# Image 0's norm, projection, q, k and values laid under image 1's scan from tile 28 on, and image 1's same chain laid into the first pairs of image 0's attention

## The chip, the cores and the metric

The kernel runs on the 8 cores of one Trainium2 chip. The batch has 16 images; each core computes two of them (image 0 and image 1 below) with the same program and without talking to the others. The metric is the device time in microseconds of the slowest core.

## The reference, cut to what matters

```
x = x + L0(gn(x))      # "Mamba" layer
x = x + L1(gn(x))      # neighbourhood attention layer

L0: per image, 3 branches (as it is, flipped left-right, flipped up-down):
    h   = conv3x3(x)                       # 96 -> 32 channels, 32x32 positions
    xn  = layernorm(h)
    y   = scan over 1024 positions: h[t] = exp(dt*A)*h[t-1] + dt*x*B;  y = h.C
    out = (y + D*xc) * silu(z) @ out_w + skip*xn
    concat of the 3 branches -> layernorm(96) -> proj (96x96)
L1: q, k, v = gn(x) @ w;  3 branches (window 3, 5, 7; dilation 1, 2, 3), 2 heads of 16
    attention of every position over its window, bias, softmax, times v -> proj
```

Image 0 and image 1 are independent. Within one image the layer L1 needs all of L0: its group norm is over the whole output of the projection.

## The kernel before, in words

**The scan.** The scan of one image and branch (a unit U; 3 units for each of 2 images, UNITS = 6) is cut into 8 tiles of 128 rows (8 channels by 16 states) by 1024 positions. That gives 48 tiles, T = 8U + t. Image 0 owns tiles 0 to 23, image 1 tiles 24 to 47. One tile takes these steps:

- TensorE, "decay" (L928): broadcasts dt from `stack` into one of two PSUM areas `dt_ps`; ScalarE takes the exp in place (`tile` on ACT, L1061, 128x1024).
- TensorE, "input" (L916): broadcasts dt*x into the single area `dx_ps`; it waits until VectorE has read that of the tile before.
- VectorE, "tile" (L1387): dx_ps times B into `hs`; VectorE, "scan" (L1394): the recurrence over the 1024 positions.
- GpSimd (L1498): `hs` times C; TensorE, "sum" (L945): adds two tiles into y_ps, five tiles behind; VectorE, "gate" (L1405): times silu(z), once per unit.

VectorE runs tile(T), scan(T-1), tile(T+1), scan(T), and so on.

**The chain behind the scan.** For an image, in this order: out (TensorE L956, VectorE L1411), center (TensorE L961, ScalarE square), var2 (TensorE L965, ScalarE Ln and Exp), proj (TensorE L968, VectorE L1418, then the residual sum on GpSimd or VectorE, L674), astats (VectorE L1270, L1273), agmean and agvar (TensorE L972, L976, VectorE L1258 to L1263, ScalarE), ascale (VectorE L1266), order (the normed image is written as `xg`, on ScalarE, GpSimd and VectorE, L692), qk (TensorE L982, ScalarE), and then q (f = 0) and k (f = 1) are each split in three bf16 parts: ahi (ScalarE), arest (GpSimd for q, VectorE for k, L702), amid (ScalarE), alo (GpSimd for q, VectorE for k, L706). SyncE stores each part to memory (L809) and loads it back in the layout of the scores (`qk_load`, L817, 12 DMAs for an image, into `qk_st` for image 0 and into `hs` for image 1). "values" (TensorE L991, 16 to 32 short matmuls a branch) makes v; ScalarE reads it ("value").

**The attention.** 25 pairs for an image (PAIRS), each a block of queries of one branch and both heads: score (TensorE L1007), bias, sum and minimum (VectorE L1438), exp with its sum (ScalarE), reciprocal (VectorE L1445), product (GpSimd L1525), four pairs later transpose (TensorE L1025) and its copy (VectorE L666 or ScalarE), and every third pair pv (TensorE L1048).

**What sets the order.** Nothing is reordered by a tool. `schedule()` writes a list of work items for each engine (`WORK`), and each engine runs its own list front to back, waiting on semaphores. `at(slot, items, lag)` puts items behind the work of a tile or a pair: on TensorE at that slot, on the other engines `lag` slots later (1 unless written). On TensorE the items of slot T stand between input(T+1) and decay(T+1). `slot(U, t)` is tile 8U + t, `pair(I, p)` the slot of pair p of image I.

**The front bank.** All results of the chain go through one PSUM bank, `fronts[0]` (512 columns): TensorE may write the next result only after the reader of the one before has read it (`front_free`). A few items have another bank (`bank_of`): before the change the values of image 0 use bank 2, which is a part of the scan's PSUM, and so wait for its last tile (`u_done`, L989).

The first score of image 0 waits for its 12 loads and for scan 46; the first score of image 1 waits for its own 12 loads (L999).

Of the kernel before, what the change touches and what calls it, by code (L numbers as in the profile page):

```python
# [33 lines left out]
TAPS = 4  # L34
# [98 lines left out]
def schedule():  # L133
# [76 lines left out]
    def slot(U, t):  # L210
        return TILES * U + t

    for t, h in ((0, 0), (2, 1)):
        at(slot(4, t), ("out", 0, h))
    for t, name, h in ((3, "center", 0), (4, "center", 1), (5, "var2", 0), (6, "var2", 1)):
        at(slot(4, t), (name, 0, h), lag=0)
    for t, h in ((6, 0), (7, 1)):
        at(slot(4, t), ("proj", 0, h))
    at(slot(5, 0), ("astats", 0), lag=0)
    at(slot(5, 1), ("agmean", 0), ("zero", 0), lag=0)  # L220
    at(slot(5, 2), ("agvar", 0), ("ascale", 0), lag=0)
# [25 lines left out]
    put(("scan", UNITS - 1, TILES - 1))  # L247
# [3 lines left out]
    def pair(I, p):  # L251
        return NTILES + 1 + PAIRS * I + p


    last = UNITS - 1
    fill = values(0, 4)
# [3 lines left out]
    for name in ("center", "var2"):  # L260
        put((name, 1, 0), (name, 1, 1), *fill.pop(0))
    put(("proj", 1, 0), ("proj", 1, 1), ("astats", 1))
    put(*fill.pop(0), *fill.pop(0))
    for n, steps in enumerate(fill):
        at(pair(0, n), *steps)


    at(pair(0, 0), ("agmean", 1))
    at(pair(0, 1), ("agvar", 1))
    at(pair(0, 3), ("ascale", 1), lag=0)  # L270
    for n, items in enumerate(([("order", 1, 0)], [("order", 1, 1)], [])):
        at(pair(0, 3 + n), *items, ("order", 1, 2, n), lag=0)
# [1354 lines left out]
```

## Time and profile before

| | |
|---|---|
| median of three runs | 441.56 us (433.98 to 443.07) |
| profiled execution, its own time | 437.43 us |
| its span on the slowest core (core 7) | 435.6 us |
| spans of the 8 cores | 420.6 to 435.6 us |
| end of the scan (last product of VectorE, L1398) | 324.16 us |
| first pair of image 0 on VectorE | 344.38 us |
| first score of image 1 | 390.39 us |

The times are from the start of the span. Busy time of an engine is the time in which it executes; an idle time is shown in brackets with the engine and line that ended it. TensorE's clock is given as the granted share of 2.4 GHz, so 0.5 is 1.2 GHz. `hs`, `stack`, `parts`, `early` (which holds `xg` and q and k in its second use) are buffers of the kernel, and a name of a buffer is often that of an earlier owner of the same memory.

### The profile page before, as it was taken

How to read it: one execution, taken by the hardware profiler on the slowest of the kernel's cores; microseconds unless marked ns; L12 is line 12 of the kernel's file. 1: busy time of each engine (PE TensorE's matmuls, PEld its weight loads, DVE VectorE, ACT ScalarE, POOL GpSimd, SP SyncE). 2: the span in 40 equal slices, each digit the busy share in tenths (PEclk: the TensorE clock that was granted, in tenths of full speed). 3: DMA queues.
4: the chain of work that ended last, by engine and by line, in shares of the span. 5: the costliest groups of instructions: out<-in, count | busy, mean ns of one | idle time of the engine just before them, and what ended most of it. 6: DMA issues, size and time to landing. Idle time of an engine off the chain costs nothing.

```text
span 435.6 us, 4707 instructions; the slowest of 8 cores (420.6 to 435.6 us)
## 1 busy us (share of the span) xinstructions
PE 281.9 (65%) x1466; PEld 111.5 (26%) x1466; DVE 298.5 (69%) x536; ACT 211.0 (48%) x446; POOL 192.2 (44%) x150
## 2 busy tenths in 40 slices
PE   2899000293599656647668649735679579957984
PEld 2433000021122101101101102211115545855562
DVE  3314000044399899999999998999984476848784
ACT  1126000084165955735834725424265388857692
POOL 2000000610087549648648647747674136434460
PEclk9999655598556869979868878975599659988899
DMA  6001285707216334143204202400028401960101
GB/s 176 1 1 7 18 237 132 111 11 137 82 43 138 45 57 123 54 84 87 61 12 101 69 1 62 118 0 2 0 54 191 82 2 38 184 108 1 38 2 38
DMA packets 29313, 29.48 MB, mean 68 GB/s; under 512 B 14809, under 2 KB 21721, under 8 KB 29289
## 3 DMA queue, kind: packets, MB, share of 16 engines
q1 hardware_dynamic: 29145, 28.79, 30.4%
q10 hardware_dynamic: 144, 0.39, 0.3%
q8 instruction: 12, 0.20, 0.2%
q14 instruction: 12, 0.10, 0.1%
HBM read 15.26 MB, written 6.05 MB: 49 GB/s over the span
## 4 chain that ended last, share of the span: by engine, by line
PE 27%; DVE 25%; issue 24%; DMA 13%; ACT 6%; SPq 2%; POOL 1%; ACTq 0%; DVEq 0%
DVE hs L1394 8%; DVE hs L1387 6%; PE psum L869 6%; DMA parts_scratch<-parts 5%; DMA stack<-part 3%; DVE arena L1362 3%; PE psum L916 2%; PE psum L1025 2%; PE psum L928 2%; PE psum L945 2%; PE psum L1048 2%; PE psum L982 2%; DMA wts<-in_weights 2%; PE psum L890 2%; DVE stack L1438 1%
## 5 line engine op out<-in xcount | busy, mean ns | idle before, releaser
L1498 POOL TENSOR_TENSOR hs<-hs,arena 128x1024 f32<-128x1024 f32 x47 | 117.7, 2504 | 100.8 <-DVE hs L1394 100.3
L1394 DVE TENSOR_TENSOR_SCAN hs<-psum,hs 128x1024 f32<-128x1024 f32 x48 | 109.3, 2279 | 1.2 <-ACT psum L1061 1.2
L1061 ACT ACTIVATE psum<-psum,a_col 128x1024 f32<-128x1024 f32 x48 | 52.0, 1084 | 87.3 <-PE psum L928 87.1
L1387 DVE TENSOR_TENSOR hs<-psum,arena 128x1024 f32<-128x1024 f32 x48 | 58.2, 1213 | 13.7 <-PE psum L916 13.6
L916 PE MATMUL psum<-stack,pick_dt 96*128 96x512 bf16 x96 | 37.2, 478 | 35.6 <-DVE hs L1387 24.4
L1525 POOL TENSOR_TENSOR stack<-stack,rden 128x384 f32<-128x384 f32 (+4 forms) x50 | 35.2, 707 | 47.6 <-DVE rden L1445 47.5
L928 PE MATMUL psum<-stack,pick_dt 96*128 96x512 bf16 x96 | 36.8, 473 | 27.8 <-DVE hs L1394 27.7
L1061 ACT ACTIVATE stack<-stack,mx 128x192 f32<-128x192 f32 (+4 forms) x100 | 41.2, 414 | 16.2 <-DVE mx L1438 16.0
L1357 DVE SCALAR_TENSOR_TENSOR arena<-arena 128x512 f32<-128x512 f32 x6 | 4.0, 675 | 53.1 <-ACT arena L1061 53.1
L1480 POOL TENSOR_TENSOR bias<-hs,bias 128x192 f32<-128x192 f32 x6 | 3.4, 587 | 76.6 <-DMA hs<-plane_scratch 76.6
L1438 DVE CUSTOM_DVE_ANT_0 stack<-psum,bias 128x192 f32<-128x192 f32 (+4 forms) x100 | 27.2, 307 | 13.5 <-PE psum L1007 12.8
L869 PE MATMUL psum<-early 96*96 96x512 f32 x72 | 34.8, 629 | 2.1 <-DVE early L1327 2.1
L945 PE MATMUL psum<-hs,consts 128*32 128x512 f32 x192 | 34.8, 787 | 1.8 <-DVE hs L1398 0.9
L890 PE MATMUL psum<-xn,in_xw 128*64 128x512 f32 x24 | 8.6, 820 | 41.4 <-issue 41.4
L1025 PE MATMUL psum<-consts,stack 128*96 128x128 f32 (+4 forms) x164 | 29.5, 301 | 2.2 <-POOL stack L1525 0.7
L916 PEld LDWEIGHTS psum<-stack,pick_dt 96*128 96x128 bf16 x96 | 7.0, 106 | 78.2 <-DVE hs L1387 38.3
L1061 ACT ACTIVATE xz<-psum,wts 128x512 f32<-128x512 f32 x6 | 4.1, 675 | 44.8 <-PE psum L890 44.8
L666 DVE COPY xz<-psum 96x512 f32<-96x512 f32 (+1 forms) x32 | 21.8, 680 | 4.7 <-PE psum L1025 4.3
L928 PEld LDWEIGHTS psum<-stack,pick_dt 96*128 96x128 bf16 x96 | 7.0, 105 | 66.8 <-DVE hs L1394 46.8
L1061 ACT ACTIVATE part<-arena 128x512 bf16<-128x512 f32 x24 | 14.6, 624 | 13.8 <-DVE arena L1369 8.9
L1025 PEld LDWEIGHTS psum<-consts,stack 128*96 128x96 f32 (+4 forms) x164 | 19.7, 145 | 4.2 <-POOL stack L1525 2.4
L1061 ACT ACTIVATION_READ_ACCUMULATOR stack<-stack,mx 128x1 f32 (+3 forms) x100 | 18.8, 188 | 0.0
(148 smaller groups left out, 485.6 us busy)
## 6 DMA issues: line engine op xcount, KB each, us to landing
arena<-bc_scratch SPq DMA_DIRECT2D x12, 512.0 KB
stack<-part SPq DMA_DIRECT2D x24, 192.0 KB, 3.4
xn<-xseq SPq DMA_DIRECT2D x6, 512.0 KB, 7.5
parts_scratch<-parts SPq DMA_DIRECT2D x12, 192.0 KB, 4.9
qk_st<-parts_scratch SPq DMA_DIRECT2D x12, 192.0 KB, 5.1
hs<-parts_scratch SPq DMA_DIRECT2D x12, 192.0 KB, 5.6
xin<-in_x SPq DMA_DIRECT2D x2, 384.0 KB, 6.7
bc_scratch<-bc_raw SPq DMA_DIRECT2D x6, 128.0 KB
```

The source lines that it names most:

```text
L666: return op(pt[0:n, ring(I, p), 0:cols], pt_ps[0:n, bank(I, p), 0:cols], *func)
L869: i = nc.tensor.matmul(conv_ps[I][h][0:C, :], conv_w[:, tap, :], xpad[:, I, y0 + h * H // 2:y0 + (h + 1) * H // 2, x0:x0 + W], start=tap = ...
L916: i = nc.tensor.matmul(dx_ps[:, columns(h)], pick_dt[:, t // 2, :], stack[:, v, 1, 2 * h + t % 2, :], start=True, stop=True)
L928: i = nc.tensor.matmul(dt_ps[T % 2][:, columns(h)], pick_dt[:, t // 2, :], stack[:, U % 2, 0, 2 * h + t % 2, :], start=True, stop=True)
L945: i = nc.tensor.matmul(y_ps[o:o + CB, :], sum_states[:, m, :], hs[:, (U * TILES + 2 * m + g) % RING, columns(h)], start=m == 0, stop=m == ...
L1025: m = nc.tensor.transpose(pt_ps[0:nk, bank(I, p), o:o + nq], sc[0:nq, ring(I, p), h, at:at + nk], ident[0:nq, 0:nq])
L1061: return nc.scalar.activation(out, in_, func, **k)
L1387: tt(hs[:, T % RING, :], dx_ps, bc[:, v, 0, :], ALU.mult).then_inc(u_done, 1)
L1394: nc.vector.tensor_tensor_scan(state, dt_ps[T % 2], state, 0.0, ALU.mult, ALU.add).then_inc(scan_done, 1)
L1438: nc.vector.tensor_tensor_reduce(sc[0:nq, r, h, 0:nk], s_ps[0:nq, bank(I, p), h * SEG:h * SEG + nk], bias(br, i, h), -1.0, 3e38, ALU.add, ...
L1498: tt(state, state, bc[:, v, 1, :], ALU.mult).then_inc(hc_done, 1)
L1525: tt(e, e, rden[0:nq, r, :].rearrange("p (h o) -> p h o", o=1).to_broadcast([nq, HEADS, nk]), ALU.mult).then_inc(norm_done, 1)
```

## The change

The order of the work is changed, and with it two small rules.

- Image 0: out moves from tiles 32 and 34 to 28 and 30, center, var2 and proj from 35 to 39 to 32 to 36, the statistics and the norm from 40 to 42 to 37 to 39, order from 43 and 44 to 39 and 40. The four qk items, of which three stood in tiles 45 to 47 and one behind the scan, stand two and two in tiles 41 and 42. The split into parts, its stores and loads, and all values, which stood behind the scan, stand in tiles 42 to 47.
- Image 1: the chain from the last sum to astats, which ran in one piece between the scan and the attention, is laid into pairs 0 to 6 of image 0's attention. What follows it there comes later: agmean at pair 6 (was 0), order at 9 to 11 (was 3 to 5), qk at 11 to 14 (was 6 to 12), the parts from 13 on (was 9), the last load at 19 (was 17).
- The values of image 0 use the common bank 0, and no longer wait for the scan's last tile. Two thirds of the third branch's order of image 1 run on GpSimd instead of VectorE.

The core of the diff:

```diff
-    for t, h in ((0, 0), (2, 1)):
-        at(slot(4, t), ("out", 0, h))
...
-    at(slot(5, 5), ("qk", 0, 0, 0))
-    at(slot(5, 6), ("qk", 0, 0, 1))
-    at(slot(5, 7), ("ahi", 0, 0), lag=0)
-    at(slot(5, 7), ("qk", 0, 1, 0))
+    at(slot(3, 4), ("out", 0, 0))
+    at(slot(3, 6), ("out", 0, 1))
...
+    at(slot(4, 2), ("var2", 0, 0), lag=0)
+    at(slot(4, 2), ("var2", 0, 1))
...
+    at(slot(5, 1), ("qk", 0, 0, 0), ("qk", 0, 0, 1), lag=0)
+    at(slot(5, 2), ("qk", 0, 1, 0), ("qk", 0, 1, 1), ("ahi", 0, 0), ("arest", 0, 0), lag=0)
+    at(slot(5, 3), ("ahi", 0, 1), ("arest", 0, 1), ("amid", 0, 0), ("qk_load", 0, 0, 0), ("qk_load", 0, 1, 0), lag=0)
+    at(slot(5, 4), ("amid", 0, 1), ("alo", 0, 0), ("alo", 0, 1), lag=0)
...
-    put(("sum", last, TAPS - 2), ("qk", 0, 1, 1), ("sum", last, TAPS - 1), ("gate", last), ("qk_load", 0, 0, 0),
...
+    at(pair(0, 0), ("sum", last, TAPS - 1))
+    at(pair(0, 1), ("gate", last), ("zero", 1), lag=0)
+    at(pair(0, 1), ("out", 1, 0), ("out", 1, 1))
...
-    if item[0] in ("value", "values") and item[1] == 0:
-        return 2
...
-                return item[1] == 0 and item[3] < 2
+                return item[3] < 2
...
-
-                        pe.wait_ge(u_done, NTILES)
```

TensorE, tiles 45 to 47 before (L928 decay, L916 input, L945 sum, L982 qk; one qk item is x3, and `early` holds the normed image):

```order
L945 MATMUL psum<-hs,consts 32x512 x4
L916 MATMUL psum<-stack,pick_dt 128x512 x2
L982 MATMUL psum<-early,wts 32x512 x3
L928 MATMUL psum<-stack,pick_dt 128x512 x2
L951 MATMUL psum<-xz,d_diag 128x512
L916 MATMUL psum<-stack,pick_dt 128x512 x2
L982 MATMUL psum<-early,wts 32x512 x3
```

TensorE, tiles 41 to 43 now (one or two lines lower in the file: L927 decay, L915 input, L944 sum, L981 qk, L988 values):

```order
L915 MATMUL psum<-stack,pick_dt 128x512 x2
L981 MATMUL psum<-early,wts 32x512 x6
L927 MATMUL psum<-stack,pick_dt 128x512 x2
L915 MATMUL psum<-stack,pick_dt 128x512 x2
L981 MATMUL psum<-early,wts 32x512 x6
L988 MATMUL psum<-wts,early 96x32 x8
L927 MATMUL psum<-stack,pick_dt 128x512 x2
L944 MATMUL psum<-hs,consts 32x512 x4
L915 MATMUL psum<-stack,pick_dt 128x512 x2
L988 MATMUL psum<-wts,early 96x32 x8
```

Each tile of the scan had at most one qk item ahead of the next decay; tiles 41 and 42 now have two, the second with values behind them.

VectorE, the end of the scan and what followed before (L1398 is the last product, L702 and L706 are arest and alo of k, L1411 out, L1418 proj, L674 to L1273 the residual and the statistics of image 1):

```order
L1394 SCALAR_TENSOR_TENSOR hs<-psum,hs 128x1024 x2
L1398 TENSOR_TENSOR hs<-hs,arena 128x1024
L1405 TENSOR_TENSOR yg<-psum,xz 128x512
L702 TENSOR_TENSOR sq<-early,parts 96x1024
L1411 SCALAR_TENSOR_TENSOR ys<-xseq,wts,psum 96x512 x2
L706 TENSOR_TENSOR parts<-sq,parts 96x1024
L1418 TENSOR_TENSOR ys<-psum,sq 96x512 x2
L674 TENSOR_TENSOR xin<-ys,xin 96x512
```

VectorE, tiles 42 to 47 and the first pair now (L1384 tile, L1391 scan, L701 and L705 arest and alo of k, L1395 the last product, L1435 a pair):

```order
L1391 SCALAR_TENSOR_TENSOR hs<-psum,hs 128x1024
L701 TENSOR_TENSOR sq<-early,parts 96x1024
L1384 TENSOR_TENSOR hs<-psum,arena 128x1024
L1391 SCALAR_TENSOR_TENSOR hs<-psum,hs 128x1024
L1402 TENSOR_TENSOR yg<-psum,xz 128x512
L705 TENSOR_TENSOR parts<-sq,parts 96x1024
L1384 TENSOR_TENSOR hs<-psum,arena 128x1024
```

Both steps of k stand between scans now; behind the last product the first pair follows at once.

SyncE, image 1's parts before (L809 a store of a part, L817 its loads):

```order
L809 DMA parts_scratch<-parts 96x1024 x3
L817 DMA hs<-parts_scratch 16x6x1024 x3
L809 DMA parts_scratch<-parts 96x1024
L817 DMA hs<-parts_scratch 16x6x1024 x2
L809 DMA parts_scratch<-parts 96x1024
L817 DMA hs<-parts_scratch 16x6x1024 x4
L809 DMA parts_scratch<-parts 96x1024
L817 DMA hs<-parts_scratch 16x6x1024 x3
```

SyncE, image 1's parts now (L808 a store, L816 its loads):

```order
L808 DMA parts_scratch<-parts 96x1024
L816 DMA hs<-parts_scratch 16x6x1024 x3
L808 DMA parts_scratch<-parts 96x1024 x3
L816 DMA hs<-parts_scratch 16x6x1024 x5
L808 DMA parts_scratch<-parts 96x1024
L816 DMA hs<-parts_scratch 16x6x1024
L808 DMA parts_scratch<-parts 96x1024
L816 DMA hs<-parts_scratch 16x6x1024 x3
```

The first loads now stand directly behind the first store, for whose landing they wait, and ahead of the stores of the other parts.

## Rows read from the trace of the kernel before

**Rows 1.** The page, chain that ended last: share of the span by engine
```profile
PE 27%; DVE 25%; issue 24%; DMA 13%; ACT 6%; SPq 2%; POOL 1%; ACTq 0%; DVEq 0%
```
**Rows 2.** Windows: us, busy PE, PEld, DVE, ACT, POOL, clock, DMA share, GB/s
```profile
219.00:281.00 62.00, 44.24 (x156) 8.95 (x152) 60.06 (x44) 31.05 (x40) 39.59 (x19) 0.82 0.25 64
281.00:324.16 43.16, 26.14 (x102) 5.97 (x102) 41.87 (x33) 15.98 (x21) 27.49 (x20) 0.72 0.02 5
324.16:344.40 20.24, 13.92 (x101) 8.22 (x101) 8.74 (x13) 7.83 (x11) 6.59 (x6) 0.90 0.81 166
344.40:391.00 46.60, 38.19 (x368) 28.94 (x367) 30.95 (x158) 36.15 (x132) 21.41 (x26) 0.79 0.41 77
```
**Rows 3.** Timeline of VectorE, end of scan to first pair: start, us, instruction [idle before]
```profile
322.84 1.32 DVE L1398 TENSOR_TENSOR hs<-hs,arena 128x1024 f32<-128x1024 f32 x1
...
326.04 1.21 DVE L702 TENSOR_TENSOR sq<-early,parts 96x1024 f32<-96x1024 f32 x1
...
328.90 1.63 DVE L706 TENSOR_TENSOR parts<-sq,parts 96x1024 bf16<-96x1024 f32 x1
...
339.57 0.20 DVE L1273 BATCH_NORM_AGGREGATE small<-bst 96x2 f32<-96x12 f32 x1
344.38 0.36 DVE L1438 CUSTOM_DVE_ANT_0 stack<-psum,bias 128x192 f32<-128x192 f32 x1 [4.60 <-PE psum L1007]
```
**Rows 4.** Chain of waits, 324 to 346: image 0's last stores and loads
```profile
331.56 4.95 DMA parts_scratch<-parts
...
337.83 5.96 DMA qk_st<-parts_scratch
```
**Rows 5.** Timeline of VectorE, ascale of image 1
```profile
349.47 0.14 DVE L1266 SCALAR_TENSOR_TENSOR small<-small 96x1 f32<-96x1 f32 x1
```
**Rows 6.** Chain of waits, 363 to 391: image 1's parts up to its first score
```profile
363.70 1.06 ACT parts L1061
...
372.14 5.88 DMA parts_scratch<-parts
...
378.38 0.43 SPq L817
...
379.79 6.83 DMA parts_scratch<-parts
...
386.64 3.71 DMA hs<-parts_scratch
...
390.39 0.50 PE psum L1007 x2
```
**Rows 7.** The page, costliest groups: tile and scan on VectorE
```profile
L1394 DVE TENSOR_TENSOR_SCAN hs<-psum,hs 128x1024 f32<-128x1024 f32 x48 | 109.3, 2279 | 1.2 <-ACT psum L1061 1.2
L1387 DVE TENSOR_TENSOR hs<-psum,arena 128x1024 f32<-128x1024 f32 x48 | 58.2, 1213 | 13.7 <-PE psum L916 13.6
```
**Rows 8.** Timeline of TensorE and ScalarE, qk under the scan
```profile
312.21 1.93 PE L982 MATMUL psum<-early,wts 96*32 96x512 f32 x6
317.09 1.06 PE L982 MATMUL psum<-early,wts 96*32 96x512 f32 x6
316.16 0.67 ACT L1061 ACTIVATE early<-psum,q_bias 96x512 f32<-96x512 f32 x1
```
**Rows 9.** Timeline of VectorE and GpSimd, steps between two scans
```profile
229.53 0.67 DVE L713 TENSOR_TENSOR arena<-arena,part 128x512 f32<-128x512 f32 x1
292.97 2.19 DVE L1263 TENSOR_TENSOR small<-small 96x1 f32<-96x1 f32 x1
292.79 2.36 POOL L1498 TENSOR_TENSOR hs<-hs,arena 128x1024 f32<-128x1024 f32 x1 [5.54 <-DVE hs L1394]
```
**Rows 10.** Timeline, tiles 30 to 32
```profile
241.07 0.67 ACT L1061 ACTIVATE xz<-psum,wts 128x512 f32<-128x512 f32 x1
242.37 1.94 PE L945 MATMUL psum<-hs,consts 128*32 128x512 f32 x8
245.21 1.22 DVE L1387 TENSOR_TENSOR hs<-psum,arena 128x1024 f32<-128x1024 f32 x1 [0.56 <-PE psum L916]
```

More of the change, by code:

```diff
@@ L246, in schedule @@
         finish(T)
-    put(("scan", UNITS - 1, TILES - 1))
+    last = UNITS - 1
+    put(("scan", UNITS - 1, TILES - 1), ("sum", last, TAPS - 2))
     finish(NTILES)
[L251 to L256, printed above, removed]
-    put(("sum", last, TAPS - 2), ("qk", 0, 1, 1), ("sum", last, TAPS - 1), ("gate", last), ("qk_load", 0, 0, 0),
-        ("ahi", 0, 1), ("arest", 0, 0), ("arest", 0, 1), ("amid", 0, 0), ("qk_load", 0, 1, 0), ("amid", 0, 1),
-        ("out", 1, 0), ("out", 1, 1), ("alo", 0, 0), ("alo", 0, 1), ("zero", 1), *(("qk_load", 0, f, m) for m in (1, 2) for f in range(2)))
@@ L260, in schedule @@
[L260 to L270, printed above, removed]
+    at(pair(0, 0), ("sum", last, TAPS - 1))
+    at(pair(0, 1), ("gate", last), ("zero", 1), lag=0)
+    at(pair(0, 1), ("out", 1, 0), ("out", 1, 1))
@@ L271, in schedule @@
+    at(pair(0, 2), ("center", 1, 0), ("center", 1, 1))
+    at(pair(0, 3), ("var2", 1, 0), ("var2", 1, 1))
+    at(pair(0, 4), ("proj", 1, 0), ("proj", 1, 1))
+    at(pair(0, 5), ("astats", 1))
+    at(pair(0, 6), ("agmean", 1))
+    at(pair(0, 7), ("agvar", 1))
+    at(pair(0, 9), ("ascale", 1), lag=0)
     for n, items in enumerate(([("order", 1, 0)], [("order", 1, 1)], [])):
-        at(pair(0, 3 + n), *items, ("order", 1, 2, n), lag=0)
+        at(pair(0, 9 + n), *items, ("order", 1, 2, n), lag=0)
@@ L273, in schedule @@
     for n in range(4):
-        at(pair(0, 6 + 2 * n), ("qk", 1, *divmod(n, 2)))
-    for f, first in enumerate((9, 13)):
+        at(pair(0, 11 + n), ("qk", 1, *divmod(n, 2)))
+    for f, first in enumerate((13, 15)):
         for n, name in enumerate(("ahi", "arest", "amid", "alo")):
             at(pair(0, first + n), (name, 1, f), lag=0)
-    for n, f, m in ((12, 0, 0), (13, 0, 1), (15, 1, 0), (15, 0, 2), (17, 1, 1), (17, 1, 2)):
+    for n, f, m in ((14, 0, 0), (16, 0, 1), (16, 1, 0), (17, 0, 2), (18, 1, 1), (19, 1, 2)):
@@ L280, in schedule @@
         at(pair(0, n), ("qk_load", 1, f, m), lag=0)
-    for n, steps in zip((14, 15, 17, 18, 20, 21, 22), values(1, 4)):
+    for n, steps in zip((15, 16, 17, 18, 20, 21, 22), values(1, 4)):
         at(pair(0, n), *steps)
```

23 lines of the change are left out of this document (14 added, 9 removed).

## The prediction

> **What bounds the kernel now.** I read the chain that ended last first, then the busy time by stretch, then the timelines around the two places that the change touches. The chain is spread over TensorE, VectorE, DMA and plain issue time [rows 1]: no single engine bounds the whole span, so each stage must be read by itself.
>
> The stretches show three kinds of stage [rows 2]. Under the scan VectorE is full: 60.06 of 62.00 us busy from 219 to 281, and 41.87 of 43.16 from there to the scan's end. Between scan and attention, 324.16 to 344.40, it is busy for only 8.74 of 20.24 us; DMA is at 0.81. This is the hole that the change wants to close. In the attention of image 0 no engine is full: VectorE 30.95 and ScalarE 36.15 of 46.60 us.
>
> The hole: VectorE's last product ends at 322.84 + 1.32 = 324.16, and I call this point S; the first pair runs at 344.38, and what it waits for is a score [rows 3]. That score waits for the parts of q and k: the last group of stores goes out at 331.56 and the loads land at 337.83 + 5.96 = 343.79 [rows 4].
>
> The second place is the one that decides. Image 1's first score stands at 390.39, directly behind a load [rows 6]. So the attention of image 0 does not set when that of image 1 starts: the chain of image 1 does, out of S through norm, projection, q, k, stores and loads. It takes 390.39 - 324.16 = 66.2 us, and from there to the end of the span it is 435.6 - 390.4 = 45.2 us, which the change leaves alone. The span is S + 66.2 + 45.2. Both of the first two terms change.
>
> **The scan's end, S.** VectorE is full, so each thing that it gains, or waits for, moves S. From tile 28 to 36 the steps out and proj only move to earlier slots; their work is the same. What is new:
>
> 1. arest and alo of k on VectorE, which stood in the hole: 1.21 and 1.63 [rows 3], together 2.8. That is the price in the hole, and both ran there.
> 2. Both read two operands from SBUF while GpSimd forms a product after every scan. One row shows what this can cost: a subtraction-sized step on one column (L1263) took 2.19 us beside GpSimd's 2.36 us product, where a like one (L1266) took 0.14 [rows 5, 9]. Another shows the reverse: L713, right behind a scan, took its 0.67 [rows 9]. For two steps that is 0 to 4.2 us. I take one blocked, 2.1: alo stands behind the gate, so GpSimd has begun by then; arest waits for ScalarE anyway. The Trainium skill (SBUF — State Buffer, "Who interferes with whom") says that a VectorE step with two SBUF inputs and a GpSimd step that reads SBUF exclude each other, and that the one issued first keeps the pair to its end. The two rows agree. By that rule alone both steps would be caught, and the sum would be 2.1 higher.
> 3. Two qk items in a tile, through one bank. One qk takes 1.93 us at half clock or 1.06 at full, and its reader 0.67 [rows 8]; with two hand-offs of 0.1 the next can start 2.8 or 1.9 us later. From the end of tile 41 to ahi(k), which arest on VectorE waits for, TensorE and ScalarE run: input 1.0, qk 1.9, read 0.8, qk 1.9, decay and input 1.2, qk 1.1, read 0.8, qk 1.1, read 0.8, values 0.4, decay 0.6, exp 1.1, ahi 1.1, other hand-offs 0.6: 14.4 us, with the clock rising after the second qk. (0.6, 0.4 and the exp of 1.1 are estimates by the size of these rows.) VectorE in this time has three scans and two tiles, 3 x 2.22 + 2 x 1.16 = 9.0 (the means less their overlap of 0.06 [rows 7]). It waits 5.4. All at full clock 3; all at half clock 9. I take 5.3.
> 4. out of half 1 behind tile 30 waits until ScalarE has read in_x, behind the table load: that is at 241.07 + 0.67 = 241.7. Then out 1.1 to 1.9, decay 1.0, sum 1.94, input 0.9, so tile 32 at 246.7 to 247.5, where it stands at 245.21 with 0.56 of wait already [rows 10]. 1.5 to 2.3; I take 2.
> 5. Two var2 in slot 34, with a read by ScalarE between: by the same sum 0.7 at full and 3.3 at half clock; I take 1.
> 6. Gone: waits of VectorE for TensorE that today's slots cause. Over the whole scan there are 13.7 us in 9 times [rows 7], but in the touched part only 62.00 - 60.06 + 43.16 - 41.87 = 3.2 [rows 2]. Most of these should go: -2.2, between 0 and -3.2.
>
> Sum: 2.8 + 2.1 + 5.3 + 2 + 1 - 2.2 = +11.0. All low ends: 2.8 + 0 + 3 + 1.5 + 0.7 - 3.2 = 4.8; all high ends: 2.8 + 4.2 + 9 + 2.3 + 3.3 = 21.6. The new S is at 335.2. The values' matmuls, which move into tiles 42 to 47, I cost at nothing beyond point 3: TensorE has some 10 us free in the last 43, and behind tile 44 no one waits for them before VectorE's next tile; without that cover each group is a stall of under 1 us.
>
> Is the first score ready by then? alo of k ends about 13.8 us ahead of S (three tiles, four scans, the product). From the last stores to the landed loads it was 343.79 - 331.56 = 12.2 [rows 4], and SyncE may be held 1 or 2 us by the loads ahead. So the hole closes, to within a us.
>
> **The chain of image 1, from S to its first score.** Before: S to ascale, at 349.47 + 0.14 = 349.6, is 25.4; ascale to ahi(q), at 363.70 + 1.06 = 364.8, is 15.2; from there to 390.4 it is 25.6. Sum 66.2 [rows 3, 5, 6]. After:
>
> - S to ascale. The bare chain took from 324.16 to the statistics at 339.77, 15.6, less the two steps of k in between (2.8): 12.8. From the first pair to ascale it is 349.6 - 344.4 = 5.2. What goes is the wait for the loads between them. What comes is a pair's work ahead of each step: VectorE has 30.95 / 25 = 1.24 us a pair and ScalarE 36.15 / 25 = 1.45 [rows 2], at four and two steps; 0 to 7.9, and since the engines idle in part, I take 3.3. Together 21.3.
> - ascale to ahi(q): six pair slots took 15.2, 2.5 each; now it is four slots, 9 to 13. 4 x 2.5 = 10, at least 4 x 46.6 / 25 = 7.5, at most the 15.2.
> - ahi(q) to the first score. SyncE is a queue, and the loads of the first part now stand in it right behind its store. A store takes 5.9 to land, a load's issue 0.43, the last store 6.8, the last load 3.7 [rows 6]. So: 5.9 for the store, 1.3 for three loads, and only then the three stores that were long ready; the first lands 5.9 later, five loads issue 2.1, a store and a load 0.8, then the last store 6.8 and the last load 3.7: 26.5. With stores of 4.95 and loads of 5.96 [rows 4] it is between 23 and 29.
>
> Sum: 21.3 + 10 + 26.5 = 57.8, so -8.4. The low ends make 48.5, the high ends 70. 25 pairs would be through earlier, some 50 us behind S, so TensorE waits for image 1's loads longer than now (4 us).
>
> **The sum.** 435.6 + 11.0 - 8.4 = 438.2 of span, and with the 1.8 us between span and own time of the profiled execution (437.43) 440.0. The time of the profiled run is 1% below the median of 441.56, inside the runs' own spread (433.98 to 443.07). Some 2% is what this kernel's measurement can tell from no change.
>
> **The rivals.**
>
> Faster: the stalls under the scan are small, since TensorE, with more to do, keeps its full clock. Today the clock is granted at 0.72 in the scan's last stretch against 0.82 before it [rows 2], and it falls where VectorE's long steps leave TensorE idle. If points 3 to 6 come out at their low ends, S moves by 4.8, and if ascale comes at S + 19, the chain is 55.5 and 10.7 shorter: 435.6 + 4.8 - 10.7 + 1.8 = 431.5; with ascale to ahi(q) at 7.5 as well 429. Against it: items of two engines alternate in one bank, and this costs hand-offs at any clock.
>
> Slower: the one front bank. It now carries out, in_x, dt, center, bc, var2 and proj in tiles 28 to 36 and four qk and three groups of values in tiles 41 to 46, and each waits for a reader that is itself behind an exp or a VectorE step. At half clock throughout, points 3, 4 and 5 are 9 + 2.3 + 3.3, and both steps of k are blocked: S moves by 2.8 + 4.2 + 14.6 - 2.2 = 19.4, and the time is 437.4 + 19.4 - 8.4 = 448.4. It decides from 17 us on (8.8, that is 2%, plus the 8.4). For it speaks that VectorE is full and takes nothing back.
>
> The change doesn't close the hole: if the parts of k come 5 us late because of SyncE's order, the first pair waits 5 us, but the chain of image 1 waits with it only behind its first step. At most 445.
>
> The pairs, not image 1's chain, bound the second half: 25 pairs with all of the chain's work among them take over 57.8 us. Now they take 42 us; it would need 0.6 us more in each. Then 441 to 445.
>
> **How the numbers follow.** Forecast, the two moves roughly cancel: 0.45. Faster by over 2%: 0.23. Slower by the bank: 0.13. A hole that stays: 0.07, pairs that bound: 0.12; these two end mostly within 2%, one in four of them above. So faster 0.23, same 0.6, slower 0.17. The likeliest time is 440; the range takes in the faster rival's low end and the slower one's centre, 428 to 449.
>
> **What would show it.** Right: scan's last product ending at 332 to 339; VectorE idle 3 us or more ahead of L701 or of the tile in slots 42 to 44, for TensorE or ScalarE; the first pair within 2 us of the last product; ascale in pair 9 at S + 20 to 23; image 1's first score 55 to 61 us behind S, after a wait on a load that is longer than 4 us. Wrong: S below 331 or above 342, or a first score of image 1 that waits for no load.

## The result, and the profile after

The changed kernel took 461.25 us (median of four, 458.95 to 464.77) against 439.25 of the kernel before (four, 433.98 to 443.07). The ratio is 1.053, with a 95% interval of 1.0455 to 1.0606: slower. The forecast was 440.0, in a range of 428 to 449. The profiled execution took 459.21 us, its slowest core (core 6) 457.1. Any version has executions in which the cores of one die run some per cent longer at a lower clock, so the ratios use the other executions alone, and of e6, c2 and c3 below, whose profiled executions were of the longer kind, the stages are read and not the totals.

How long the stages took, worked out from the rows of VectorE and TensorE on each core (medians over the 8 cores, us; S is the end of the last product, "pair" the first pair of image 0, "score" the first score of image 1):

```
                 tile 28 to S   S to pair   S to score   score to end   tile 28 to end
before               93.3          21.8        67.3          43.5          204.4
after               114.5          -0.1        67.2          45.0          226.3
```

Everything ahead of tile 28 is left out of this table and of all that follow: tile 0 starts anywhere between 101 and 126 us, on different cores and executions of every kernel here, and this says nothing of the change. The two stages that the prediction is about differ far less between the cores (113.6 to 116.4 us under the scan after the change, 91.9 to 94.1 before). The 21.9 us more in the last column agree with the 22.0 between the two medians of the time.

The stretches of the slowest core after, and ahead of them the same stretch of the scan before (columns as in [rows 2]):

```profile
230.11:324.16 94.05, 63.05 (x238) 13.91 (x234) 90.93 (x69) 43.31 (x56) 61.92 (x36) 0.79 0.17 43
```
```profile
230.22:344.95 114.73, 83.82 (x324) 24.17 (x320) 98.13 (x71) 47.71 (x63) 65.56 (x37) 0.69 0.30 64
345.01:412.22 67.21, 53.66 (x379) 34.52 (x378) 35.23 (x161) 39.91 (x135) 26.33 (x36) 0.70 0.30 54
412.22:457.10 44.88, 34.93 (x363) 23.74 (x362) 31.96 (x162) 28.75 (x121) 17.97 (x26) 0.92 0.07 19
```

Tile 28 starts at the same time in both (230.11, 230.22), and S is 20.8 us later. VectorE is 7.2 us busier for two more instructions, and it is idle for 16.6 us where it was for 3.1. The last stretch, from image 1's first score on, is what it was. The chain that ended last has moved from DMA to TensorE (compare [rows 1]):

```profile
PE 32%; DVE 27%; issue 24%; DMA 7%; ACT 6%; POOL 1%; SPq 0%; DVEq 0%; ACTq 0%
```

The waits of VectorE from tile 28 to S (total, times, longest), before and after:

```profile
DVE hs L1387 <- PE psum L916: 2.8, 4, 1.1
```
```profile
DVE hs L1384 <- PE psum L915: 8.5, 4, 3.1
DVE sq L701 <- ACT parts L1058: 7.7, 1, 7.7
```

Each of them in VectorE's timeline after, with the long steps and the end of the stage:

```profile
239.69 1.22 DVE L1384 TENSOR_TENSOR hs<-psum,arena 128x1024 f32<-128x1024 f32 x1 [0.92 <-PE psum L915]
249.71 1.22 DVE L1384 TENSOR_TENSOR hs<-psum,arena 128x1024 f32<-128x1024 f32 x1 [2.48 <-PE psum L915]
271.53 1.23 DVE L1384 TENSOR_TENSOR hs<-psum,arena 128x1024 f32<-128x1024 f32 x1 [3.12 <-PE psum L915]
279.38 3.20 DVE L717 TENSOR_TENSOR part<-arena,part 128x512 bf16<-128x512 f32 x1
298.01 5.68 DVE L691 TENSOR_SCALAR early<-xin,small 96x110 f32<-96x110 f32 x3
312.35 1.23 DVE L1384 TENSOR_TENSOR hs<-psum,arena 128x1024 f32<-128x1024 f32 x1 [2.02 <-PE psum L915]
323.44 1.22 DVE L701 TENSOR_TENSOR sq<-early,parts 96x1024 f32<-96x1024 f32 x1 [7.66 <-ACT parts L1058]
328.49 3.00 DVE L705 TENSOR_TENSOR parts<-sq,parts 96x1024 bf16<-96x1024 f32 x1
343.66 1.29 DVE L1395 TENSOR_TENSOR hs<-hs,arena 128x1024 f32<-128x1024 f32 x1
345.01 0.36 DVE L1435 CUSTOM_DVE_ANT_0 stack<-psum,bias 128x192 f32<-128x192 f32 x1
```

The five waits sum to 16.2. On all eight cores the 2.02 and the 7.66 are the same to 0.01 us. The others vary: on the other seven cores tile 36 waits 0.6 to 2.1 and not 3.1, and waits of about 1 us stand ahead of tile 40, alo of k and tile 46. The largest, 7.66 ahead of arest of k, is explained by TensorE and ScalarE in tiles 41 and 42:

```profile
303.62 1.20 DVE L1384 TENSOR_TENSOR hs<-psum,arena 128x1024 f32<-128x1024 f32 x1
304.88 1.04 PE L915 MATMUL psum<-stack,pick_dt 96*128 96x512 bf16 x2 [3.83 <-DVE hs L1384]
305.85 1.93 PE L981 MATMUL psum<-early,wts 96*32 96x512 f32 x6
308.57 1.93 PE L981 MATMUL psum<-early,wts 96*32 96x512 f32 x6 [0.79 <-ACT early L1058]
312.25 1.93 PE L981 MATMUL psum<-early,wts 96*32 96x512 f32 x6
314.97 1.93 PE L981 MATMUL psum<-early,wts 96*32 96x512 f32 x6 [0.79 <-ACT early L1058]
317.54 1.04 ACT L1058 ACTIVATE parts<-early 96x1024 bf16<-96x1024 f32 x1
317.69 2.77 PE L988 MATMUL psum<-wts,early 96*96 96x32 f32 x16 [0.79 <-ACT early L1058]
320.27 1.04 PE L927 MATMUL psum<-stack,pick_dt 96*128 96x512 bf16 x2
321.35 1.09 ACT L1058 ACTIVATE psum<-psum,a_col 128x1024 f32<-128x1024 f32 x1 [2.77 <-PE psum L927]
322.36 1.04 ACT L1058 ACTIVATE parts<-early 96x1024 bf16<-96x1024 f32 x1
```

From the end of tile 41 (304.82) to that of ahi(k) (323.40) it takes 18.6 us. All four qk run at half clock (1.93 each). The bank is waited for three times, by each second qk and by the values, 0.79 each time. ahi of q (317.54) is through at 318.58, but ahi of k stands behind the exp of tile 43, this behind decay, this behind 16 matmuls of the values, and these behind the last qk. So k's first part comes at 322.36, and VectorE, whose list is fixed, stands before arest(k) with a tile and a scan behind it. The hand-offs of the bank are 2.4 of the 18.6 us; most of the rest is work that stands in line on TensorE.

In the second half the wait for loads is gone. Image 1's first score follows directly on TensorE's own work (the chain of waits):

```profile
402.40 1.85 PE psum L1045 x16
404.25 1.77 PE psum L988 x8
...
406.65 1.36 PE psum L988 x8
...
410.37 1.85 PE psum L1045 x16
412.22 0.45 PE psum L1004 x2
```

Before, a load of 3.71 us stood directly ahead of it [rows 6]. Now the last load had landed at 408.87, 3.3 us ahead of that score.

### The profile page after: what moved, and what is told of

Read it like the earlier page. It is cut to its first block, busy times and chain, and to the rows that moved or that the text cites. A ratio compares the mean times of both kernels' runs of the same rounds, so it can differ in the third digit from the quotient of the medians.

```text
span 457.1 us, 4701 instructions; the slowest of 8 cores (441.3 to 457.1 us)
## 1 busy us (share of the span) xinstructions
PE 301.7 (66%) x1466; PEld 119.0 (26%) x1466; DVE 300.9 (66%) x530; ACT 211.0 (46%) x446; POOL 194.2 (42%) x156
## 4 chain that ended last, share of the span: by engine, by line
PE 32%; DVE 27%; issue 24%; DMA 7%; ACT 6%; POOL 1%; SPq 0%; DVEq 0%; ACTq 0%
DVE hs L1391 9%; PE psum L868 6%; DVE hs L1384 6%; PE psum L1022 3%; PE psum L981 3%; DMA stack<-part 3%; PE psum L988 3%; PE psum L1045 2%; DVE arena L1359 2%; PE psum L944 2%; PE psum L927 2%; PE psum L915 2%; PE psum L1004 2%; DMA qk_st<-parts_scratch 2%; DVE stack L1435 2%
## 5 line engine op out<-in xcount | busy, mean ns | idle before, releaser
L1391 DVE TENSOR_TENSOR_SCAN hs<-psum,hs 128x1024 f32<-128x1024 f32 x48 | 109.2, 2277 | 0.0
L1384 DVE TENSOR_TENSOR hs<-psum,arena 128x1024 f32<-128x1024 f32 x48 | 58.1, 1210 | 18.2 <-PE psum L915 18.1
L915 PE MATMUL psum<-stack,pick_dt 96*128 96x512 bf16 x96 | 36.9, 475 | 30.1 <-DVE hs L1384 18.9
L927 PE MATMUL psum<-stack,pick_dt 96*128 96x512 bf16 x96 | 37.5, 482 | 22.2 <-DVE hs L1391 22.2
L944 PE MATMUL psum<-hs,consts 128*32 128x512 f32 x192 | 36.4, 841 | 0.5 <-ACT sq L1058 0.4
L665 DVE COPY xz<-psum 96x512 f32<-96x512 f32 (+1 forms) x32 | 21.9, 684 | 20.7 <-PE psum L1022 20.4
L1435 DVE CUSTOM_DVE_ANT_0 stack<-psum,bias 128x192 f32<-128x192 f32 (+4 forms) x100 | 27.2, 309 | 9.1 <-PE psum L1004 7.8
L1022 PE MATMUL psum<-consts,stack 128*96 128x128 f32 (+4 forms) x164 | 31.0, 312 | 1.8 <-POOL stack L1522 0.7
L915 PEld LDWEIGHTS psum<-stack,pick_dt 96*128 96x128 bf16 x96 | 7.1, 105 | 73.1 <-DVE hs L1384 32.4
L988 PE MATMUL psum<-wts,early 96*80 96x32 f32 (+4 forms) x164 | 21.3, 291 | 5.9 <-ACT xseq L1058 2.0
L988 PEld LDWEIGHTS psum<-wts,early 96*80 96x80 f32 (+4 forms) x164 | 20.9, 217 | 11.1 <-ACT early L1058 3.7
L927 PEld LDWEIGHTS psum<-stack,pick_dt 96*128 96x128 bf16 x96 | 7.9, 115 | 59.7 <-DVE hs L1391 39.1
L1022 PEld LDWEIGHTS psum<-consts,stack 128*96 128x96 f32 (+4 forms) x164 | 20.8, 152 | 3.8 <-POOL stack L1522 2.4
```

The source lines that it names most:

```text
L915: i = nc.tensor.matmul(dx_ps[:, columns(h)], pick_dt[:, t // 2, :], stack[:, v, 1, 2 * h + t % 2, :], start=True, stop=True)
L927: i = nc.tensor.matmul(dt_ps[T % 2][:, columns(h)], pick_dt[:, t // 2, :], stack[:, U % 2, 0, 2 * h + t % 2, :], start=True, stop=True)
L944: i = nc.tensor.matmul(y_ps[o:o + CB, :], sum_states[:, m, :], hs[:, (U * TILES + 2 * m + g) % RING, columns(h)], start=m == 0, stop=m == ...
L988: m = nc.tensor.matmul(front[0:nk, index * CB:(index + 1) * CB], positions(xg[:, br, :], br, i, c), v_w[:, br, :], start=True, stop=True)
L1022: m = nc.tensor.transpose(pt_ps[0:nk, bank(I, p), o:o + nq], sc[0:nq, ring(I, p), h, at:at + nk], ident[0:nq, 0:nq])
L1384: tt(hs[:, T % RING, :], dx_ps, bc[:, v, 0, :], ALU.mult).then_inc(u_done, 1)
```

## The experiments

Theory A: each item laid under the full VectorE costs its hand-offs through one bank and its place in three in-order queues, and above all the two tiles with two qk do. Theory B: something else that moved with it (the values, the blocked steps, the loads) holds the time. The expectations name them in the terms of each run. No run gives qk a second bank, so the bank's part and the queues' part are told apart only by the 0.79 us of each hand-off.

Medians over the 8 cores as above; "ratio" is that to the kernel before, with its interval, where there is one:

```
                                     tile 28  S to   S to   score   ratio
                                     to S     pair   score  to end
before                                93.3    21.8   67.3   43.5
after                                114.5    -0.1   67.2   45.0    1.053  (1.0455 to 1.0606)
e1_image0_alone                      114.3    15.5   60.9   43.2    1.0315 (1.012 to 1.0511)
e2_image1_alone                       93.8    22.1   89.4   42.5    1.0405 (1.0142 to 1.0668)
e3_k_parts_one_tile_later            113.9     1.4   68.2   43.5    1.0423 (1.0256 to 1.0591)
e4_values_out_of_scan                113.6    -0.1   69.3   42.6    1.0661 (1.0431 to 1.089)
e5_one_qk_per_tile                   103.3    24.1   71.1   43.3    1.0299 (1.0217 to 1.038)
e6_early_chain_only                   99.8    22.6   68.2   43.9    none, median 450.5
c1_stores_before_loads                93.7    25.9   70.9   42.9    1.0142 (1.007 to 1.0215)
c2_one_tile_earlier                   96.3    28.0   73.5   45.1    none, median 450.33
e7_one_qk_early_loads                103.3    18.2   64.5   43.4    none, 442.49 to 444.7 of before
e10_two_qk_per_tile_alone             99.1    21.5   68.3   43.7    one time, 446.55
e9_values1_in_image1                 114.5    -0.1   63.7   61.8    one time, 475.87
c3_one_tile_earlier_loads_as_before   96.5    27.3   74.4   43.2    none, median 451.34
```

**The two halves of the change, each alone.** e1 keeps image 0's part and gives image 1 its old chain; e2 is the reverse.

```diff
-    at(pair(0, 0), ("sum", last, TAPS - 1))
-    at(pair(0, 1), ("gate", last), ("zero", 1), lag=0)
...
+    put(("sum", last, TAPS - 1), ("gate", last), ("out", 1, 0), ("out", 1, 1), ("zero", 1))
+    for name in ("center", "var2", "proj"):
+        put((name, 1, 0), (name, 1, 1))
+    put(("astats", 1))
```

> Image 0's move under the scan as in the changed kernel; image 1's chain in one piece between scan and pairs, as before the change. Theory A (each of the two moves costs by itself: the first by VectorE's waits under the scan, the second because every step of image 1's chain now waits for a pair's work on TensorE, VectorE and ScalarE): the scan ends as late as in the changed kernel (about 345 us on its slowest core), but from there to image 1's first score it takes the 66.2 us of before less the 4.6 us wait for the loads and less the two steps of k (2.8), about 59; time about 450. Rival B (everything behind the scan is slow because of TensorE's clock or because TensorE's work is too much there, wherever the chain stands): 67 us again, time 458 to 462.

> Image 0's steps where they were before the change; image 1's chain laid into the pairs as in the changed kernel. Theory A: the scan ends at 324, the first pair still waits for the loads until about 344, and image 1's chain starts only there and takes some 67 us to its first score: time about 458. Rival (the loss is in the scan alone, the chain in the pairs is as fast as it was): at most 445.

Image 0's part alone costs all of the 21 us under the scan, and gives back 6.4 of S to score. Image 1's part alone costs nothing under the scan and 22.1 behind it, since its chain then starts only with the first pair, behind the loads that the hole waits for. In one piece (e1) the chain of image 1 takes 60.9 us, in the pairs (after) 67.2: the second half of the change loses 6.3 us even with the hole closed. The same stretch in e1 shows where:

```profile
349.90:410.90 61.00, 46.96 (x380) 28.51 (x380) 36.78 (x167) 39.37 (x135) 23.94 (x30) 0.81 0.32 59
```

That is as many instructions of TensorE (380, after 379), but 46.96 us of them against 53.66, at a granted clock of 0.81 against 0.70. The 6.7 us are about what the stretch is longer. Half of them lie in the 82 matmuls of image 1's values, which took 7.8 us in e1 and 11.3 after.

**Is the wait before arest(k) worth moving?** One tile later for k's parts.

```diff
-    at(slot(5, 3), ("ahi", 0, 1), ("arest", 0, 1), ("amid", 0, 0), ...
-    at(slot(5, 4), ("amid", 0, 1), ("alo", 0, 0), ("alo", 0, 1), lag=0)
+    at(slot(5, 3), ("ahi", 0, 1), ("amid", 0, 0), ...
+    at(slot(5, 4), ("arest", 0, 1), ("alo", 0, 0), lag=0)
+    at(slot(5, 5), ("amid", 0, 1), ("alo", 0, 1), ...
```

> The changed kernel with arest, amid and alo of k one tile later. Theory A: VectorE's 7.7 us wait for ahi(k) in slot 43 shrinks to under 1 and the scan ends 6 to 7 us sooner; the loads of image 0 then end some 3 to 4 us behind the scan, so 3 us are left of it: time 455 to 457. Rival (the wait only moves to the tile behind, as TensorE is late there anyway): scan's end within 2 us of the changed kernel's, time 459 to 463.

The rival held. S came 0.6 us sooner, no more; the waits of VectorE for TensorE in this stage (core 6):

```profile
DVE hs L1384 <- PE psum L915: 15.8, 7, 8.4
```

The 7.7 ahead of arest is gone, and the next tile waits 8.4 for TensorE in its place. The late thing is the row of qk, values, decay, sum and input on TensorE, whoever stands before it.

**The values.** They go back behind the scan, in the first pairs, with a bank of their own as before the change.

```diff
-    for n, (br, first, end) in enumerate(((0, 0, 4), ...
-        at(slot(5, 2 + n), *(("values", 0, br, i) for i in range(first, end)), ...
+    for n, steps in enumerate(values(0, 4)):
+        at(pair(0, n), *steps)
```

> The changed kernel with image 0's values back in a bank of their own, in pairs 0 to 6. Theory A (the waits are from the four qk items, values are filler): the scan ends 0 to 2 us sooner, and the pairs become slower by the values' 9 us of matmuls in part: 460 to 465. Rival (values under the scan are what holds VectorE, as they use the front bank): the scan ends 5 us sooner or more, time 455 or less.

Under the scan they cost 0.9 us by the median; in the pairs 2.1 more, and 7 on cores 4 and 5. So moving them gains next to nothing. But they were part of the wait. Without them it is 4.79 us on every core, 2.87 shorter, and what this gave was taken back beside GpSimd (core 5):

```profile
323.43 2.12 POOL L703 TENSOR_TENSOR rest<-early,parts 96x1024 f32<-96x1024 f32 x1 [5.91 <-ACT parts L1062]
325.33 3.60 DVE L703 TENSOR_TENSOR sq<-early,parts 96x1024 f32<-96x1024 f32 x1 [4.79 <-ACT parts L1062]
325.51 2.34 POOL L1499 TENSOR_TENSOR hs<-hs,arena 128x1024 f32<-128x1024 f32 x1
332.77 3.00 DVE L707 TENSOR_TENSOR parts<-sq,parts 96x1024 bf16<-96x1024 f32 x1
```

arest of k, which took 1.22 in the changed kernel, comes 2.9 us earlier, meets GpSimd's arest of q and the product behind it, and takes 3.60. VectorE is idle for 11.7 to 15.5 us in this stage, where it was for 16.6 to 19.7, and busy for 99.7 to 100.2, where it was for 96.3 to 98.1.

**One qk in a tile.** e5 puts the four qk in tiles 41 to 44, ahi of q in 43 and of k in 45, and the loads, k's alo and the values behind the scan; image 1 as in e1. Against e1:

```diff
-    at(slot(5, 1), ("qk", 0, 0, 0), ("qk", 0, 0, 1), lag=0)
-    at(slot(5, 2), ("qk", 0, 1, 0), ("qk", 0, 1, 1), ("ahi", 0, 0), ("arest", 0, 0), lag=0)
...
+    for n in range(4):
+        at(slot(5, 1 + n), ("qk", 0, *divmod(n, 2)))
+    at(slot(5, 3), ("ahi", 0, 0), lag=0)
+    at(slot(5, 4), ("arest", 0, 0), lag=0)
+    at(slot(5, 5), ("amid", 0, 0), ("ahi", 0, 1), lag=0)
...
```

> As the run with image 0's move alone (image 1's chain in one piece), but the four qk items of image 0 stand one in each of tiles 41 to 44, read one tile later, the parts follow in tiles 43 to 47 with a tile between a step and the step that needs it, the last step of k, all loads (behind all stores) and the values stand behind the scan. Theory A (the wait in tiles 41 to 43 is two bank hand-offs in one tile and a step laid in the same slot as its source): VectorE has no wait over 1 us behind tile 40, and from tile 28 to the scan's end it takes 101 to 103 us instead of 114; from there to image 1's first score 61 again; time about 12 us under that run's. Rival (the stall is TensorE's half clock, and comes with any four qk under the scan): 109 us or more from tile 28 to the scan's end.

The stage falls by 11.0 us against e1, so the doubled qk, with k's parts close behind them and the values, hold half of the loss. (A wait of 2.0 to 2.1 us is left ahead of tile 44; the expectation had none over 1.) But with all 12 loads behind the scan the first pair is 24.1 us behind S, not 15, and the score 71.1, not 61. So the ratio is close to that of e1 (1.030 and 1.032).

**The early slots alone, and the doubled qk alone.** e6 is the kernel before with only out to order in the new slots; e10 is the kernel before with its four qk two and two in tiles 45 and 46.

```diff
-    at(slot(5, 5), ("qk", 0, 0, 0))
-    at(slot(5, 6), ("qk", 0, 0, 1))
+    at(slot(5, 5), ("qk", 0, 0, 0), ("qk", 0, 0, 1), lag=0)
+    at(slot(5, 6), ("qk", 0, 1, 0), ("qk", 0, 1, 1), lag=0)
...
```

> Only out to order of image 0 stand in the changed kernel's earlier slots (28 to 40); qk, parts, values and image 1's chain are where they were before the change. Theory A (the earlier slots cost what VectorE waits in tiles 30, 32 and 36 and is locked out in tile 37, less what it waited there before): from tile 28 to the scan's end 97 to 99 us instead of 93, and 67 from there to image 1's first score as before; time about 5 us over before. Rival (all of the scan's loss is behind tile 40): within 1.5 us of before.

> The kernel before the change with nothing changed but the four qk items of image 0: two each in tiles 45 and 46, read in the same tile, instead of one each in tiles 45, 46, 47 and behind the scan. Theory A (two hand-offs of one bank in a tile hold TensorE past the next input): VectorE waits 2 to 5 us in tiles 46 and 47, tile 28 to the scan's end is 96 to 98 us instead of 93. Rival (doubled qk is harmless, the wait came only from arest(k) behind it): at most 94 us.

e6 costs 6.5 us, e10 5.8, both in the stage that they touch. VectorE's waits for TensorE from tile 28 to S, on the slowest core of each, are 8.9 us in e6 and 5.0 in e10, where before had 2.8. (That core of e6 is its longest, 102.4; on six of the other seven VectorE is idle for 6.3 to 6.6 us in all, on one for 7.6.)

```profile
DVE hs L1389 <- PE psum L918: 8.9, 6, 2.4
```
```profile
DVE hs L1386 <- PE psum L915: 5.0, 3, 3.5
```

e6 also shows that not all of it is waiting. It gives VectorE and TensorE no instruction more than before (69 and 238 in this stage), and yet both are busy for longer (core 4):

```profile
217.30:316.73 99.43, 68.70 (x238) 13.89 (x234) 93.15 (x69) 43.62 (x55) 61.48 (x36) 0.74 0.15 37
```

VectorE is busy for 93.1 to 93.3 us on all cores of e6 and for 90.8 to 91.1 before: 2.3 of the 6.5 us are old steps that take longer in their new places. TensorE's granted clock in this stage is 0.70 to 0.74, where it was 0.77 to 0.82.

So the 21.0 us of e1 divide by runs as follows: early slots 6.5 (e6 less before); one qk a tile, and all parts but k's alo under the scan, 3.5 (e5 less e6); and 11.0 (e1 less e5) for the doubling together with the close order of the parts, k's alo, the loads and the values. In e10 the doubling costs 5.8, but in other tiles and with the fourth qk brought under the scan as well, and the values cost 0.9 in e4; these two need not add up inside the 11.0.

**Stores and loads.** c1 is the kernel before with all six stores of image 0 ahead of its loads, and four of image 1's six load items behind its last store. c2 adds to it that image 0's chain begins one tile earlier. c3 is c2 with before's order of stores and loads.

```diff
-    put(..., ("gate", last), ("qk_load", 0, 0, 0),
-        ("ahi", 0, 1), ("arest", 0, 0), ("arest", 0, 1), ("amid", 0, 0), ("qk_load", 0, 1, 0), ("amid", 0, 1),
+    put(..., ("gate", last),
+        ("ahi", 0, 1), ("arest", 0, 0), ("arest", 0, 1), ("amid", 0, 0), ("amid", 0, 1),
+        ..., *(("qk_load", 0, f, m) for m in range(3) for f in range(2)))
...
+    EARLY = 1
+    first = slot(4, 0) - EARLY
+    at(first + 17, ("amid", 0, 0), ("ahi", 0, 1), lag=0)
```

> The kernel before the change with SyncE's queue in another order: all stores of an image's parts ahead of the loads that would wait for them (image 0: all six stores, then the twelve loads; image 1: q's first two loads where they were, the others behind the last store). Theory A (SyncE held ready stores behind waiting loads): the first pair 2 us sooner and image 1's wait 3 us shorter, so 62 to 63 us from the scan's end to image 1's first score instead of 67; time 4 to 5 us under before. Rival (six stores at once are slower each, and all end when they did): within 1 us of before.

> The run with stores before loads, and image 0's chain one tile earlier with its spacing kept (out in tiles 28 and 32, center 34 and 35, var2 36 and 37, proj 37 and 38, statistics to order 39 to 43, one qk in each of tiles 44 to 47, ahi(q) in 46, arest(q) in 47). Theory A (what costs under the scan is doubled-up slots, not the early start as such): tile 28 to the scan's end 93 to 95 us, the scan's end to image 1's first score 58 to 60 us (the parts of image 0 are ready 3 us sooner), time 6 to 8 us under before. Rival: the bank is already full at one item a tile, the scan's end moves by 4 us or more and eats the gain.

> Image 0's chain one tile earlier with its spacing kept, with SyncE's stores and loads interleaved as in the kernel before. Theory A: tile 28 to the scan's end 96 us (3.5 more than before, as in the run with the same order and all stores first), the first pair 17 to 19 us behind the scan's end (28 there, 22 before), image 1's first score 62 to 64 us behind it; together within 2 us of the kernel before. Rival (the loads are as late with this order too): 5 us slower or more.

c1 refutes my idea that stores behind loads are what is late: the first pair came 4.1 us later. Its hole (core 1) moves the same 3.4 MB as before's 20.24 us at 166 GB/s, only over a longer time:

```profile
323.50:349.50 26.00, 15.44 (x100) 8.58 (x101) 8.32 (x12) 7.84 (x11) 6.61 (x6) 0.81 0.73 129
```

c2 and c3 are as late by either order, so the order does not explain c2. ScalarE and GpSimd in c3 (core 6, S at 332.6) show what does:

```profile
331.46 3.11 POOL L705 TENSOR_TENSOR rest<-early,parts 96x1024 f32<-96x1024 f32 x1
```
```profile
334.61 1.06 ACT L1064 ACTIVATE parts<-rest 96x1024 bf16<-96x1024 f32 x1 [3.65 <-POOL rest L705]
335.57 1.04 ACT L1064 ACTIVATE parts<-early 96x1024 bf16<-96x1024 f32 x1
```

I had written amid(q) ahead of ahi(k). ScalarE waits 3.65 us in amid(q) for a GpSimd step that stands behind a product of the scan, with the ready ahi(k) queued behind it; k's chain of arest, amid, alo, store and load then starts 3 us behind S. c2 has the same list; that it is late for the same reason was read in c3 alone.

**Loads under the scan.** e7 is e5 with one of the six load items (two DMAs each) in tile 45 and two in tile 47.

```diff
+    at(slot(5, 5), ("amid", 0, 0), ("ahi", 0, 1), ("qk_load", 0, 0, 0), lag=0)
+    at(slot(5, 7), ("qk_load", 0, 1, 0), ("qk_load", 0, 0, 1), ("amid", 0, 1), lag=0)
```

> The run with one qk per tile, but the loads of the first three finished parts go out under the scan as soon as their stores have landed, instead of all twelve behind the last store. Theory A (twelve loads at once are bound by the DMA engines, that is why the first pair came 24 us behind the scan's end there): first pair 15 to 18 us behind the scan's end, image 1's first score 61 to 63 us behind it instead of 71; tile 28 to the scan's end as in that run, 103; so 7 to 9 us less than it and some 3 us more than the kernel before. Rival (the last part's store and load alone take the 24 us): no change.

Half of image 0's loads under the scan bring the first pair from 24.1 to 18.2 us behind S and the score from 71.1 to 64.5, at no cost to S. It is the best version of the new order: 442.49 against 444.7 of the kernel before beside it, a difference that can't be told from none, and its stages from tile 28 on sum to 7.1 us more than before's. The total does not show these, as it also holds what stands ahead of tile 28.

**What bounds the pairs after.** Image 1's values go out of image 0's pairs into image 1's own.

```diff
-    for n, steps in zip((15, 16, 17, 18, 20, 21, 22), values(1, 4)):
-        at(pair(0, n), *steps)
+    for n, steps in enumerate(values(1, 4)):
+        at(pair(1, n), *steps)
```

> The changed kernel with image 1's values in the first seven pairs of image 1 instead of pairs 15 to 22 of image 0. Theory A (in the changed kernel the first score of image 1 no longer waits for its loads but for TensorE's queue, in which the values stand): it comes 63 to 64 us behind the scan's end instead of 67, now behind a load, and the values cost 2 to 4 us in image 1's pairs. Rival (the chain of parts and loads sets it): 67 us as before this edit.

The first score came 3.5 us sooner, now behind a load for 4.3 us. So after's chain was set by TensorE's queue and not by its loads, which landed 0.8 to 3.8 us ahead of the score on its eight cores. What followed took 16.8 us longer, not 2 to 4. The first 17 us of image 1's attention there (core 5):

```profile
411.70:429.00 17.30, 16.36 (x117) 15.27 (x118) 4.79 (x28) 6.59 (x25) 3.48 (x5) 0.52 0.01 1
```

TensorE is full (16.36 of 17.30, of which 10.6 are the values' matmuls) at a granted clock of 0.52, that is almost wholly at 1.2 GHz, with VectorE at 4.79. This is one execution; its eight cores take 57.6 to 62.1 us from score to end.

## Why the prediction was wrong

The rival "the one front bank" comes nearest. It put S 19.4 us later, which came out at 20.8, and gave it 0.13. That its sum fits is in part luck: it has 14.6 for waits that were 16.2, 7.0 for the two steps of k, which took 4.2, and nothing for old steps that grew by 3.0. Its time, 448.4, is too low, as it kept the gain of 8.4 in the second half. By the forecast's own steps (one core of each; the split over the terms is read from rows, not isolated by runs):

- **The scan's end, +11.0; measured +20.8.** This is the step that failed. VectorE waited 13.4 us more than before (16.2 less 2.8), where the sum had 6.1, and was busy 7.2 us more, where it had 4.9.
  - Point 3, the two qk in a tile, taken as 5.3 with 9 at its high end, was 2.02 + 7.66 = 9.7. This is the largest miss. From the end of tile 41 to ahi(k) it took 18.6 us and not 14.4. The values between the last qk and decay, counted as 0.4, took 2.77: the cover that I took for granted was not there, and e4 takes 2.87 off this wait. The clock, assumed to rise after the second qk, did not: two qk at 1.93 for 1.1 and decay at 1.04 for 0.6 make another 2.1.
  - Point 4, taken as 2: tile 32 waits 2.48 where it waited 0.56, so this came as said. But tile 30 waits 0.92 behind half 0 of out, and no term held that.
  - Point 5, taken as 1: tile 36 waits 3.12, of which 1.14 stood there before.
  - Point 6, -2.2: with the new waits counted in full, the four old ones, 2.8, are gone.
- **The new steps on VectorE, 2.8 + 2.1; measured 1.22 + 3.00.** One of two was blocked, as taken, but by luck: arest came to a free GpSimd only since ahi(k) was so late, and in e4, with less wait, both are blocked (3.60, 3.00). And steps that were there already changed with their new place: L717 took 3.20 for 0.67, L691 5.68 for 3.68, while a step of the residual sum fell from 2.37 to 0.69. That is 3.0 us more in all, for which the forecast had no term; e6, with no new step, shows 2.3.
- **Which steps are blocked.** GpSimd's steps around L717 and ahead of arest in the changed kernel:

```profile
278.46 1.26 POOL L673 TENSOR_TENSOR xin<-ys,xin 96x512 f32<-96x512 f32 x1
279.69 2.34 POOL L1495 TENSOR_TENSOR hs<-hs,arena 128x1024 f32<-128x1024 f32 x1
320.74 2.35 POOL L1495 TENSOR_TENSOR hs<-hs,arena 128x1024 f32<-128x1024 f32 x1
```

arest (323.44) ran its 1.22 beside no step of GpSimd, whose product had ended at 323.09, and alo (328.49) took 3.00 beside a product that had begun at 328.07. So not both steps were caught. What counts is whether a step of GpSimd is in progress when VectorE's comes: by that, the trace agrees with the Trainium skill (SBUF — State Buffer, "Who interferes with whom"), that the one issued first keeps the pair to its end. It also shows a case that costs more: L717 (279.38) and e4's arest (325.33) came while one step of GpSimd ran and the next was right behind it. They took 3.20 and 3.60, while the product, which began after them, took its usual 2.34. So they waited for both steps, and of two that were due the later one went first.

- **The hole closes.** Right: the first pair stands at 345.01, 0.06 us behind S. But this saved nothing in the sum, as image 1's chain from S on took as long as before.
- **The chain of image 1, 57.8; measured 67.2.** Wrong too. S to ascale (370.30 - 344.95) took 25.4, not 21.3, ascale to ahi(q) 12.1, not 10, and from there to the score 29.7, not 26.5. In the first two the share of the pairs' work ahead of each step of the chain was taken too low. In the last, stores and loads came as added up, 26.3 us from ahi(q) (382.52) to the last landing (408.87), but the score then stood in TensorE's queue for another 3.3. So the rival "the pairs bound", given 0.12, holds at the end of this stretch; e9 shows it, and e1 prices the laying in pairs at 6.3 us. Its own time, 441 to 445, left the scan's end as forecast. The prediction named a first score that waits for no load, and S above 342, as what would make it wrong; both came.
- **From the score to the end, 45.2.** Right: 44.9.

Both failed terms have something in common. I costed the work that is laid under other work by the length of its instructions, gave part of it no cost because another engine seemed to cover it, and took the middle of the range for its hand-offs. Around a full engine with in-order queues point 3 came out above its high end, and work counted as covered stood on the path. What keeps TensorE's clock at half in tiles 41 and 42 was not isolated, nor how much of the waits is the lower clock and how much the order of the queues.

## What to carry to other kernels

Work that is laid under a full engine is not hidden by it when both share a bank or an in-order queue: read who stands behind the item on each of the three engines, and spread the hand-offs of a bank over the periods of the loop (e5). Then look at what sets the end. Here a hole of 22 us was closed for 21 us of waits and longer steps, and the chain that sets the end gained nothing by it (67.3 us before, 67.2 after). A chain that sets the end is worth more in one piece than laid into other work (60.9 against 67.2 us); in e7 half of the loads, which take no time of VectorE or TensorE, went under the scan at no cost to it. And shortening one wait can lengthen the next step (e4), so count an engine's idle and busy time together.

## What the runs showed of the hardware

- The granted clock changes with the order of the same work. In e6 TensorE has the same 238 instructions under the scan as before, in other slots, and takes 68.70 us at 0.74 where it took 63.05 at 0.79. Between scan and image 1's first score, 380 and 379 instructions took 46.96 us at 0.81 (e1) and 53.66 at 0.70 (after). With more work under the scan the clock was lower too: 0.69 with TensorE busy for 83.82 of 114.73 us, 0.79 with 63.05 of 94.05.
- Short float32 matmuls of 32 columns, each with its own weights, fill TensorE at 1.2 GHz (10.6 of 16.36 us busy, in a stretch of 17.30 at a granted clock of 0.52). The same kind of work cost 0.9 us under the scan (e4), 2.1 in image 0's pairs (e4) and 16.8 in image 1's first pairs (e9).
- A VectorE step with two SBUF inputs that comes while GpSimd runs one step with the next right behind it waits for both: 3.20 us for L717 (0.67 in the kernel before) and 3.60 for arest in e4 (1.22 after).
- The set-up ahead of tile 0 differs by up to 22 us between cores of one execution (c3, 103.7 to 125.4 us), while the stages behind it mostly agree within 2 to 4 us. A change of a few us is seen in the stages and not in the total.
